# An attention layer on one core: scores handed over head by head, and the weighted values of two steps issued together with the denominators behind them

## The chip, the cores and the metric

The kernel runs on one core of a Trainium2 chip. The metric is the device time of one execution in microseconds (us). The five engines named below are PE (TensorE, matrix products), ACT (ScalarE), DVE (VectorE), POOL (GpSimd) and SP (SyncE, which here only issues transfers). PEld is the weight load of PE.

## The reference

One graph-attention layer over 8 batches of 2048 nodes with 256 features, 8 heads of 32 and a hidden width of 1024; all in float32.

```python
h = jnp.maximum(_layernorm(x), 0.0)
allowed = (adj > 0) | (jnp.swapaxes(adj, 1, 2) > 0) | eye
q, k, v = heads(h @ Wqkv.T + bqkv)
scores = jnp.einsum('bhqd,bhkd->bhqk', q * scale, k)
attn = softmax(jnp.where(allowed[:, None], scores, -inf))
ctx = jnp.einsum('bhqk,bhkd->bhqd', attn, v)
y = _layernorm(h + ctx @ Wo.T + bo, ln1_g, ln1_b)
z = _layernorm(y + relu(y @ W1.T + b1) @ W2.T + b2, ln2_g, ln2_b)
return x + z
```

## The kernel before, in words

The work is cut into 32 units, one for each batch and each block of `T` = 512 queries. A unit has `STEPS` = 32 steps: two groups of four heads (`HG` = 4), and in each group 16 tiles of 128 keys. There are 1024 steps in all. In a step:

- PE makes the scores of four heads (`scores`, L806), keys on the partitions and 512 queries along the row. Each head is one f16 product of 128x512. Two heads share one tile `slot` of two PSUM banks; there are two slots, so four banks, one a head. `scored` is raised once for two heads.
- ACT takes the exponential in place, two heads in one instruction of 128x1024 (L1117), and raises `exp_done`.
- DVE multiplies by the mask into `probs` in SBUF, two heads in one instruction (`masked_step`, L1210), and raises `masked`. When that is done, PE may write the slot again. `probs` holds `PR` = 4 steps.
- PE multiplies the probabilities by V (`weighted_values`, L837), `LAG` = 2 steps later. These products have only 32 columns of weights, so the four heads use the four column strips of the array and run side by side ("128*32" in the profile). An f32 product is two instructions in the trace, so a step has 8 of them.
- POOL adds the probabilities of two steps (`pair`, L1510), one instruction for two heads; for two groups of four steps it also adds two pairs (`quad`, L1517). PE then sums over the keys with a product with ones (`denominators`, L820), in the same four strips. `den_steps` says in which step that happens. It is 14 times in a unit.

Everything else of the layer is cut into pieces and put into the steps: projections and transposes of a chunk four units ahead (tags T, Q, K, V, N in `prep`), the turning of the mask (M, L753) for the next unit, and the output projection and the MLP of the unit before (A, B, C, D in `post`). A step has phases on PE: the scores of heads 0 and 1 and then pieces (phase 0), the scores of heads 2 and 3 and then pieces (phase 1), denominators and weighted values and then pieces (phase 2). The tables `PE_AT`, `ACT_AT`, `DVE_AT`, `POOL_AT` and `SP_AT` give each piece its step and phase by hand; on ACT and DVE phase 0 stands behind the first two heads and phase 1 behind the last two. The `_FIRST` tables are for unit 0. Each engine runs its own list strictly in that order. The pieces share two PSUM banks (`bank`).

The last four units have no chunk left to prepare, so there the T, Q, K, V and N pieces are missing and the places stay empty. After unit 31 the post-processing of the last unit stands alone.

Of the kernel before, what the change touches and what calls it, by code (L numbers as in the profile page):

```python
# [13 lines left out]
ALU = mybir.AluOpType  # L14
ACT = mybir.ActivationFunctionType
# [3 lines left out]
P = 128  # L19
# [3 lines left out]
HG = P // DH  # L23
# [28 lines left out]
PE_AT = {"T0": (0, 0), "T1": (0, 1), "Q0a": (1, 1), "Q0b": (1, 1), "Q1a": (2, 0), "M0": (2, 1), "Q1b": (3, 0),  # L52
# [9 lines left out]

ACT_AT = {"T0": (0, 0), "T1": (0, 1), "z_eps": (1, 0), "Q0": (1, 1), "sign0": (1, 1), "copy1": (2, 0),
# [6 lines left out]

DVE_AT = {"zs3": (0, 1), "z_agg": (0, 1), "M0": (2, 0), "turn1": (3, 0), "recip1": (3, 1), "scale1": (4, 0),
# [4 lines left out]

POOL_AT = {"z_pow": (0, 0), "diag0": (0, 0), "zg": (2, 0), "zo": (2, 0), "diag1": (2, 1), "res": (3, 0),
# [3 lines left out]

# [1535 lines left out]
```

## Time and profile before

| | |
|---|---|
| median of three runs | 4125.13 us (4123.25 to 4125.64) |
| the profiled execution's own time | 4124.25 us |
| span of that execution, first to last instruction | 4122.5 us |
| mean granted clock of TensorE | 0.991 |
| PE busy | 3942.1 us, 96% of the span |
| POOL, DVE, ACT busy | 3437.1, 3174.9 and 2983.6 us |

A busy share is a union of modelled durations, and matmuls overlap in the pipeline of the array. What a matmul costs is read from the distance between the starts of one row and the next in the timeline, not from the duration of a row.

### The profile page before, as it was taken

The numbers are of one execution on the slowest core, as the hardware profiler recorded it, in microseconds if no ns is written. First come the engines' busy times: TensorE is split into PE (matmuls) and PEld (weight loads), VectorE is DVE, ScalarE is ACT, GpSimd is POOL, SyncE is SP. The second block draws the span as 40 slices with busy tenths as digits, with TensorE's granted clock in tenths as the row PEclk, the third lists the DMA queues.
The fourth block names the chain that finished last, engine by engine and source line by source line (L and its number), as shares of the span: only waits on it lengthen the run. The fifth ranks groups of instructions, "written<-read, shape, count | busy, mean of one in ns | idle before, by whom it ended". The sixth has DMA issues, their size and how long they took to land.

```text
span 4122.5 us, 58699 instructions
## 1 busy us (share of the span) xinstructions
PE 3942.1 (96%) x22148; PEld 1581.5 (38%) x22148; DVE 3174.9 (77%) x3572; ACT 2983.6 (72%) x3650; POOL 3437.1 (83%) x1737
## 2 busy tenths in 40 slices
PE   6799999999999999999999999999999999999996
PEld 2234344334433334434334434334434334333323
DVE  3577878887878877877887878888787887877873
ACT  5577777777777777777777777777777777666762
POOL 4678888888888888888898888888888888888784
PEclk9899999999999999999999999999999999999998
DMA  7643355443644445344553335543354443533300
GB/s 217 209 133 113 98 160 152 129 127 113 162 125 123 133 130 167 106 120 123 163 154 113 110 115 155 163 123 117 105 160 146 127 128 107 160 88 97 92 21 16
DMA packets 441914, 525.77 MB, mean 128 GB/s; under 512 B 22304, under 2 KB 352032, under 8 KB 441632
## 3 DMA queue, kind: packets, MB, share of 16 engines
q1 hardware_dynamic: 441632, 522.02, 43.2%
q8 instruction: 176, 2.88, 0.3%
q14 instruction: 106, 0.87, 0.1%
HBM read 404.50 MB, written 117.44 MB: 127 GB/s over the span
## 4 chain that ended last, share of the span: by engine, by line
PE 75%; DVE 8%; ACT 7%; issue 5%; POOL 3%; DVEq 0%; DMA 0%; ACTq 0%; SPq 0%; POOLq 0%
PE slot L806 20%; PE ctx_ps L837 18%; PE bank L877 9%; PE bank L868 9%; PE den_ps L820 8%; DVE probs L1210 5%; ACT slot L1117 4%; PE bank L773 4%; PE bank L851 3%; DVE mask L1193 3%; PE bank L781 2%; ACT cols_sign L987 2%; POOL pairs L1510 2%; POOL pairs L1517 1%; ACT y L1054 1%
## 5 line engine op out<-in xcount | busy, mean ns | idle before, releaser
L1210 DVE TENSOR_TENSOR probs<-slot,mask 128x1024 f32<-128x1024 f32 x2048 | 2471.9, 1220 | 765.7 <-ACT slot L1117 685.3
L1510 POOL TENSOR_TENSOR pairs<-probs 128x1024 f32<-128x1024 f32 x1024 | 2401.5, 2366 | 519.6 <-DVE probs L1210 412.5
L1117 ACT ACTIVATE slot<-slot 128x1024 f32<-128x1024 f32 x2048 | 2059.6, 1011 | 1005.4 <-PE slot L806 994.6
L806 PE MATMUL slot<-q_stack,k_stack 128*128 128x512 f16 x4096 | 1224.2, 383 | 88.9 <-DVE probs L1210 86.6
L837 PE MATMUL ctx_ps<-probs,v_sb 128*32 128x512 f32 x8192 | 1083.1, 601 | 0.0
L806 PEld LDWEIGHTS slot<-q_stack,k_stack 128*128 128x128 f16 x4096 | 303.6, 97 | 1202.5 <-DVE probs L1210 867.8
L868 PE MATMUL bank<-yT,w_sb 128*128 128x512 f32 x1024 | 518.3, 600 | 1.0 <-ACT yT L1066 1.0
L877 PE MATMUL bank<-w_sb,mlp 128*128 128x256 f32 x2048 | 517.6, 384 | 0.0
L820 PE MATMUL den_ps<-pairs,ones 128*32 128x512 f32 x3584 | 473.4, 607 | 3.6 <-POOL pairs L1510 3.6
L877 PEld LDWEIGHTS bank<-w_sb,mlp 128*128 128x128 f32 x2048 | 381.4, 190 | 155.2 <-issue 53.3
L837 PEld LDWEIGHTS ctx_ps<-probs,v_sb 128*32 128x32 f32 x8192 | 204.3, 109 | 521.4 <-issue 510.3
L1193 DVE SCALAR_TENSOR_TENSOR mask<-adj_rows,bank 128x1024 uint8<-128x1024 int32 x256 | 310.0, 1211 | 42.1 <-POOL adj_rows L1455 25.1
L1517 POOL TENSOR_TENSOR pairs<-pairs 128x1024 f32<-128x1024 f32 x128 | 299.9, 2366 | 0.0
L987 ACT ACTIVATE cols_sign<-adj_cols,minus_half 128x1024 fp8e4<-128x1024 int32 x256 | 292.7, 1143 | 8.7 <-DMA adj_cols<-in_adj 8.7
L773 PE MATMUL bank<-mlp,wqkv_sb 128*128 128x512 f32 x496 | 248.9, 607 | 13.2 <-DVE mask L1193 6.9
L868 PEld LDWEIGHTS bank<-yT,w_sb 128*128 128x128 f32 x1024 | 190.0, 190 | 144.7 <-issue 89.7
L1075 ACT ACTIVATE mlp<-bank,mlp_bias 128x512 f32<-128x512 f32 x256 | 174.6, 682 | 10.8 <-PE bank L868 10.8
L781 PE MATMUL bank<-wqkv_sb,mlp 128*128 128x256 f32 x496 | 133.0, 395 | 5.7 <-DVE mask L1193 5.2
L851 PE MATMUL bank<-wo_sb,ctxT 128*128 128x256 f32 x512 | 130.0, 388 | 7.0 <-DVE ctxT L1234 7.0
L820 PEld LDWEIGHTS den_ps<-pairs,ones 128*32 128x32 f32 x3584 | 73.8, 108 | 163.0 <-issue 108.4
L773 PEld LDWEIGHTS bank<-mlp,wqkv_sb 128*128 128x128 f32 x496 | 93.0, 193 | 96.0 <-issue 60.6
L753 PE MATMUL bank<-ident,cols_sign 128*128 128x128 bf16 x1024 | 99.8, 220 | 16.6 <-POOL ident L1526 12.8
(105 smaller groups left out, 2321.5 us busy)
## 6 DMA issues: line engine op xcount, KB each, us to landing
adj_cols<-in_adj SPq DMA_DIRECT2D x256, 512.0 KB, 4.0
adj_rows<-in_adj SPq DMA_DIRECT2D x256, 512.0 KB, 4.5
qk_dram<-mlp SPq DMA_DIRECT2D x64, 512.0 KB, 4.5
q_stack<-qk_dram SPq DMA_DIRECT2D x256, 128.0 KB, 5.5
k_stack<-qk_dram SPq DMA_DIRECT2D x56, 512.0 KB, 7.6
yT<-in_x SPq DMA_DIRECT2D x33, 512.0 KB, 5.4
qk_dram<-mlp SPq DMA_DIRECT2D x64, 256.0 KB, 2.5
y<-h_dram SPq DMA_DIRECT2D x32, 512.0 KB, 4.6
```

What stands on the lines that cost most here:

```text
L773: mm = pe.matmul(use.tile[:], wqkv_sb[:, k, o * D + g * P:o * D + (g + 1) * P], place.hT[:, k, :], start=(k == 0), stop=(k == KD - 1))
L806: mm = pe.matmul(slots[half][:, e, :], k_stack[:, h, kt * P:(kt + 1) * P], q_stack[:, h, :], start=True, stop=True)
L820: mm = pe.matmul(den_ps[DH * j:DH * (j + 1), :], ones[:, 0:DH], pairs[:, m % 2, j, :], start=(k == begin), stop=(k == end - 1))
L837: mm = pe.matmul(ctx_ps[DH * j:DH * (j + 1), :], v_sb[:, kt, DH * h:DH * (h + 1)], probs[:, s % PR, j, :], start=(kt == 0), stop=(kt == KT ...
L868: mm = pe.matmul(use.tile[:], w1_sb[:, k, c * P:(c + 1) * P], yT[:, k, :], start=(k == 0), stop=(k == KD - 1))
L877: mm = pe.matmul(use.tile[:, 0:D], mlp[:, hidden(c), j * P:(j + 1) * P], w2_sb[:, c, :], start=(c == 0), stop=(c == FC - 1))
L987: act.activation(sign_bytes, adj_cols[:].rearrange("p j (k c) -> p j k c", c=P), ACT.Sign, bias=minus_half[:, 0:1], saturate=False).then_i ...
L1117: act.activation(slots[half][:], slots[half][:], ACT.Exp, scale=EXP_SCALE) \
L1193: dve.scalar_tensor_tensor(out=mask[:, at:at + PK, :], in0=adj_rows[:], scalar=0.0, in1=use.turned_signs(), op0=ALU.is_gt, op1=ALU.max).th ...
L1210: dve.tensor_tensor(probs[:, s % PR, 2 * half:2 * half + 2, :], slots[half][:], mask[:, at:at + 1, :].to_broadcast([P, 2, T]), ALU.mult).t ...
L1510: gp.tensor_tensor(pairs[:, m % 2, heads], probs[:, a, heads], probs[:, a + 1, heads], ALU.add) \
L1517: gp.tensor_tensor(pairs[:, 1, heads], pairs[:, 0, heads], pairs[:, 1, heads], ALU.add) \
```

## The change

The scores pass from PE to ACT to DVE and back one head at a time: four instructions of 128x512 a step on ACT and on DVE in place of two of 128x1024, and `scored`, `exp_done` and `masked` count heads. In phase 2 of an even step PE now issues no weighted values and no denominators. In phase 2 of an odd step it issues the weighted values of two steps, and then the denominators, whose step is one earlier than it was. The places in all five tables are set anew.

```diff
-            den_steps.setdefault(2 * m + 4, []).append(len(sums) - 1)
+            den_steps.setdefault(2 * m + 3, []).append(len(sums) - 1)
...
-            den_steps.setdefault(4 * r + 8, []).append(len(sums) - 1)
+            den_steps.setdefault(4 * r + 7, []).append(len(sums) - 1)
...
-                o = 2 * (n * STEPS + i) + half
-                wait(pe, masked, o - 1)
                 for e in range(2):
-                    h = HG * g + 2 * half + e
-                    mm = pe.matmul(slots[half][:, e, :], k_stack[:, h, kt * P:(kt + 1) * P], q_stack[:, h, :],
-                                   start=True, stop=True)
-                mm.then_inc(scored, 1)
+                    j = 2 * half + e
+
+                    wait(pe, masked, HG * (n * STEPS + i - 1) + j + 1)
+                    h = HG * g + j
+                    pe.matmul(slots[half][:, e, :], k_stack[:, h, kt * P:(kt + 1) * P], q_stack[:, h, :],
+                              start=True, stop=True).then_inc(scored, 1)
...
                         if phase == 2:
+                            if s % 2:
+                                for t in (s - LAG - 1, s - LAG):
+                                    if 0 <= t < UNITS * STEPS:
+                                        weighted_values(t)
                             for t in (i, i + STEPS):
                                 if 0 <= (s - t) // STEPS < UNITS:
                                     for k in den_steps.get(t, []):
                                         denominators((s - t) // STEPS, k)
-                            if 0 <= s - LAG < UNITS * STEPS:
-                                weighted_values(s - LAG)
...
-                            o = 2 * (n * STEPS + i) + half
-                            act.wait_ge(scored, o + 1)
-                            act.activation(slots[half][:], slots[half][:], ACT.Exp, scale=EXP_SCALE) \
-                                .then_inc(exp_done, 1)
+                            for e in range(2):
+                                act.wait_ge(scored, HG * (n * STEPS + i) + 2 * half + e + 1)
+                                act.activation(slots[half][:, e, :], slots[half][:, e, :], ACT.Exp, scale=EXP_SCALE) \
+                                    .then_inc(exp_done, 1)
...
-                dve.wait_ge(exp_done, 2 * s + half + 1)
                 at = (n % 2) * KT + i % KT
-                dve.tensor_tensor(probs[:, s % PR, 2 * half:2 * half + 2, :], slots[half][:],
-                                  mask[:, at:at + 1, :].to_broadcast([P, 2, T]), ALU.mult).then_inc(masked, 1)
+                for e in range(2):
+                    j = 2 * half + e
+                    dve.wait_ge(exp_done, HG * s + j + 1)
+                    dve.tensor_tensor(probs[:, s % PR, j, :], slots[half][:, e, :], mask[:, at, :], ALU.mult) \
+                        .then_inc(masked, 1)
...
-                gp.wait_ge(masked, 2 * (2 * m + 1) + half + 1)
+                gp.wait_ge(masked, HG * (2 * m + 1) + 2 * half + 2)
```

Of the tables two stretches are enough; a pair of numbers is (step, phase). They are from `PE_AT` and `DVE_AT`.

```diff
+         "B0": (12, 0), "B1": (12, 2), "C0a": (13, 0), "C0b": (13, 0), "C1a": (14, 1), "M3": (14, 1),
+         "C1b": (14, 2), "C2a": (15, 0), "C2b": (16, 1), "C3a": (16, 2), "C3b": (18, 0), "C4a": (18, 2),
...
+          "y0": (6, 0), "M1": (7, 0), "y1": (7, 0), "st01": (7, 1), "st23": (7, 1), "y_agg": (7, 1), "M2": (11, 0),
+          "M3": (14, 0), "xs01": (15, 1), "xs23": (16, 1), "turn0": (17, 1), "x_agg": (18, 0), "M4": (18, 1),
```

On PE, steps 13 to 15 of unit 1, before: L806 are scores, L868 the pieces C of the MLP, L753 the mask piece M3, L837 weighted values, L820 denominators.

```order
L868 MATMUL bank<-yT,w_sb 128x512 x2
L806 MATMUL slot<-q_stack,k_stack 128x512 x2
L837 MATMUL ctx_ps<-probs,v_sb 32x512 x4
L806 MATMUL slot<-q_stack,k_stack 128x512 x2
L868 MATMUL bank<-yT,w_sb 128x512
L753 MATMUL bank<-ident,cols_sign 128x128 x4
L806 MATMUL slot<-q_stack,k_stack 128x512 x2
L820 MATMUL den_ps<-pairs,ones 32x512 x4
L837 MATMUL ctx_ps<-probs,v_sb 32x512 x4
L806 MATMUL slot<-q_stack,k_stack 128x512 x2
L868 MATMUL bank<-yT,w_sb 128x512
L806 MATMUL slot<-q_stack,k_stack 128x512 x2
```

The same place after the change (the scores are L807 there).

```order
L868 MATMUL bank<-yT,w_sb 128x512 x2
L807 MATMUL slot<-q_stack,k_stack 128x512 x2
L837 MATMUL ctx_ps<-probs,v_sb 32x512 x8
L820 MATMUL den_ps<-pairs,ones 32x512 x4
L807 MATMUL slot<-q_stack,k_stack 128x512 x4
L868 MATMUL bank<-yT,w_sb 128x512
L753 MATMUL bank<-ident,cols_sign 128x128 x4
L868 MATMUL bank<-yT,w_sb 128x512
L807 MATMUL slot<-q_stack,k_stack 128x512 x2
L868 MATMUL bank<-yT,w_sb 128x512
L807 MATMUL slot<-q_stack,k_stack 128x512 x2
```

What moved: the strip products ("32x512") no longer stand between the scores of every step. They come in one block of twelve products behind the scores of the odd step, and pieces now stand between the scores of the even step and those of the odd one. Over the whole program the strip products form 514 such blocks, where they formed 1026.

On DVE, steps 5 to 7 of unit 1, before: L1210 are the mask products, L1260 adds the output projection to the residual, L1267 and L1182 are statistics, L1193 makes a piece of the mask.

```order
L1260 TENSOR_TENSOR y<-bank,y 128x512
L1210 TENSOR_TENSOR probs<-slot,mask 128x1024
L1267 BN_STATS y_stats<-y 128x6 x2
L1210 TENSOR_TENSOR probs<-slot,mask 128x1024 x2
L1193 SCALAR_TENSOR_TENSOR mask<-adj_rows,bank 128x1024
L1210 TENSOR_TENSOR probs<-slot,mask 128x1024
L1260 TENSOR_TENSOR y<-bank,y 128x512
L1210 TENSOR_TENSOR probs<-slot,mask 128x1024
L1267 BN_STATS y_stats<-y 128x6 x2
```

After, with the lines moved by four or by two.

```order
L1264 TENSOR_TENSOR y<-bank,y 128x512
L1214 TENSOR_TENSOR probs<-slot,mask 128x512 x4
L1195 SCALAR_TENSOR_TENSOR mask<-adj_rows,bank 128x1024
L1264 TENSOR_TENSOR y<-bank,y 128x512
L1214 TENSOR_TENSOR probs<-slot,mask 128x512 x2
L1271 BN_STATS y_stats<-y 128x6 x4
L1184 BN_AGGR y_mv<-y_stats 128x2 x4
```

What moved: the other work of DVE now stands together in the odd step, behind its second and its fourth head.

## Rows read from the trace of the kernel before

**Rows 1.** The page: busy time of each engine, its share and its instructions.

```profile
PE 3942.1 (96%) x22148; PEld 1581.5 (38%) x22148; DVE 3174.9 (77%) x3572; ACT 2983.6 (72%) x3650; POOL 3437.1 (83%) x1737
```

**Rows 2.** Windows of units 17, 29: us; PE, PEld, DVE, ACT, POOL busy.

```profile
2206.19:2329.21 123.02, 121.92 (x694) 49.25 (x692) 99.00 (x112) 93.06 (x114) 107.66 (x55) 1.00 0.40 121
...
3684.88:3805.50 120.62, 111.66 (x650) 41.83 (x649) 96.49 (x103) 82.65 (x96) 100.02 (x50) 1.00 0.31 93
```

**Rows 3.** Timeline of PE in unit 17: start, length, instructions.

```profile
2310.54 0.59 PE L806 MATMUL slot<-q_stack,k_stack 128*128 128x512 f16 x2
2310.97 1.03 PE L877 MATMUL bank<-w_sb,mlp 128*128 128x256 f32 x4
2311.93 1.06 PE L837 MATMUL ctx_ps<-probs,v_sb 128*32 128x512 f32 x8
2312.93 1.18 PE L806 MATMUL slot<-q_stack,k_stack 128*128 128x512 f16 x4
```

**Rows 4.** The same around the start of unit 18.

```profile
2325.63 0.39 PE L753 MATMUL bank<-ident,cols_sign 128*128 128x128 bf16 x4
2325.86 0.59 PE L806 MATMUL slot<-q_stack,k_stack 128*128 128x512 f16 x2
...
2330.51 0.60 PE L766 MATMUL bank<-ident,xh 128*128 128x128 f32 x4
2331.04 1.92 PE L820 MATMUL den_ps<-pairs,ones 128*32 128x512 f32 x16
2332.78 1.04 PE L837 MATMUL ctx_ps<-probs,v_sb 128*32 128x512 f32 x8
2333.75 1.04 PE L806 MATMUL slot<-q_stack,k_stack 128*128 128x512 f16 x4
...
2337.88 1.02 PE L773 MATMUL bank<-mlp,wqkv_sb 128*128 128x512 f32 x2
2338.74 0.59 PE L806 MATMUL slot<-q_stack,k_stack 128*128 128x512 f16 x2
```

**Rows 5.** Waits of PE in units 17 and 29: us, times, longest.

```profile
PE slot L806 <- DVE probs L1210: 1.1, 3, 0.4
...
PE slot L806 <- DVE probs L1210: 8.1, 11, 1.3
```

**Rows 6.** Timeline of all engines: a slot's way round.

```profile
2001.94 1.01 ACT L1117 ACTIVATE slot<-slot 128x1024 f32<-128x1024 f32 x1
...
2002.98 1.23 DVE L1210 TENSOR_TENSOR probs<-slot,mask 128x1024 f32<-128x1024 f32 x1 [0.58 <-ACT slot L1117]
...
2003.30 0.61 PE L806 MATMUL slot<-q_stack,k_stack 128*128 128x512 f16 x2
2003.95 1.01 ACT L1117 ACTIVATE slot<-slot 128x1024 f32<-128x1024 f32 x1
...
2004.26 0.60 PE L806 MATMUL slot<-q_stack,k_stack 128*128 128x512 f16 x2 [0.35 <-DVE probs L1210]
```

**Rows 7.** Timeline of unit 29: two in a row on POOL, DVE and ACT.

```profile
3708.53 4.70 POOL L1510 TENSOR_TENSOR pairs<-probs 128x1024 f32<-128x1024 f32 x2
...
3709.59 2.35 DVE L1210 TENSOR_TENSOR probs<-slot,mask 128x1024 f32<-128x1024 f32 x2 [0.18 <-ACT slot L1117]
...
3712.07 1.93 ACT L1117 ACTIVATE slot<-slot 128x1024 f32<-128x1024 f32 x2 [1.61 <-PE slot L806]
```

**Rows 8.** Groups by line and shape, whole span: busy us, mean ns, idle.

```profile
L1210 DVE TENSOR_TENSOR probs<-slot,mask 128x1024 f32<-128x1024 f32 x2048 | 2471.9, 1220 | 765.7 <-ACT slot L1117 685.3 <-POOL pairs L1510 30.9 <-DVE mask L1193 21.8
...
L1260 DVE TENSOR_TENSOR y<-bank,y 128x512 f32<-128x512 f32 x64 | 43.5, 679 | 4.1 <-PE bank L851 4.1
...
L1044 ACT ACTIVATE v_stage<-bank 128x512 f32<-128x512 f32 x56 | 33.2, 593 | 9.2 <-PE bank L781 5.7
```

**Rows 9.** Waits between POOL and PE, whole span: us, times, longest.

```profile
POOL pairs L1510 <- PE den_ps L820: 99.1, 42, 6.7
...
PEld den_ps L820 <- POOL pairs L1510: 45.1, 96, 4.5
```

More of the change, by code:

```diff
@@ L42 @@
 QUADS = {"pool": (5, 6), "dve": ()}
-PE_AT = {"T0": (0, 0), "T1": (0, 1), "Q0a": (1, 1), "Q0b": (1, 1), "Q1a": (2, 0), "M0": (2, 1), "Q1b": (3, 0),
[9 rows of a table removed]
-ACT_AT = {"T0": (0, 0), "T1": (0, 1), "z_eps": (1, 0), "Q0": (1, 1), "sign0": (1, 1), "copy1": (2, 0),
[6 rows of a table removed]
-DVE_AT = {"zs3": (0, 1), "z_agg": (0, 1), "M0": (2, 0), "turn1": (3, 0), "recip1": (3, 1), "scale1": (4, 0),
[4 rows of a table removed]
-POOL_AT = {"z_pow": (0, 0), "diag0": (0, 0), "zg": (2, 0), "zo": (2, 0), "diag1": (2, 1), "res": (3, 0),
[3 rows of a table removed]
-SP_AT = {"rows0": 0, "q1": 0, "k1_0": 0, "rows1": 2, "cols1": 3, "k1_1": 4, "k1_2": 4, "cols2": 6, "k1_3": 7,
[3 rows of a table removed]
+PE_AT = {"T0": (0, 2), "T1": (0, 2), "Q0a": (2, 0), "Q0b": (2, 0), "Q1a": (2, 1), "Q1b": (2, 1), "M0": (3, 1),
[9 rows of a table added]
+ACT_AT = {"sign0": (1, 0), "T0": (1, 1), "z_eps": (1, 1), "T1": (1, 1), "copy1": (1, 1), "Q0": (2, 0),
[6 rows of a table added]
+DVE_AT = {"zs3": (1, 0), "z_agg": (1, 0), "turn1": (1, 1), "recip1": (2, 0), "M0": (3, 0), "scale1": (3, 1),
[4 rows of a table added]
+POOL_AT = {"z_pow": (0, 0), "diag0": (0, 1), "zg": (1, 2), "diag1": (2, 1), "zo": (2, 2), "y_pow": (3, 2),
[3 rows of a table added]
+SP_AT = {"vg1": 0, "rows0": 0, "q1": 0, "cols1": 1, "k1_0": 1, "k1_1": 1, "k1_2": 1, "rows1": 2, "cols2": 7,
[3 rows of a table added]
 PE_FIRST = {"T0.2": (0, 2), "T1.2": (0, 2), "N.1": (0, 2), "K0a.2": (1, 0), "K0b.2": (1, 1), "K1a.2": (1, 1),
@@ L641, in _ @@
                         if tag == "q1" and u.att and n:
-                            sp.wait_ge(scored, 2 * n * STEPS)
+                            sp.wait_ge(scored, HG * n * STEPS)
                             load_q(n, 1)
@@ L689, in _ @@
                         elif tag == "q0" and n + 1 < UNITS:
-                            sp.wait_ge(scored, 2 * (n * STEPS + KT))
+                            sp.wait_ge(scored, HG * (n * STEPS + KT))
                             load_q(n + 1, 0)
@@ L826, in weighted_values @@
                 g, kt = divmod(i, KT)
-                pe.wait_ge(masked, 2 * s + 2)
+                pe.wait_ge(masked, HG * (s + 1))
                 if kt == 0:
```

48 rows, old and new, of tables (ACT_AT, DVE_AT, DVE_FIRST, PE_AT) are left out of this document.

## Prediction

> **What bounds the kernel now.** The page comes first. PE is busy for 3942 of 4122.5 us (96%), POOL 83%, DVE 77%, ACT 72% [rows 1]. A busy share of PE is a union of modelled lengths, so it says only that PE is the first suspect. The windows of single units come next. Unit 17 stands for the steady state (I set the window from its first score to the next unit's): it takes 123.0 us, of which DVE is busy 99.0, ACT 93.1 and POOL 107.7 [rows 2]. None of the three is full. The waits of one unit say the same: PE's matmul row waits for DVE only 1.1 us in all of unit 17 [rows 5]. So the unit is what PE has to issue, plus little. Unit 29, which has no chunk left to prepare, shows the second limit. PE is busy 10 us less (111.7), but the unit takes only 2.4 us less (120.6) [rows 2], and the waits of PE for DVE have grown to 8.1 us [rows 5]. The round of a slot, from PE to ACT to DVE and back, stands close behind PE.
>
> What PE issues in a unit is worked out from distances between starts. Two scores take 0.43 us [rows 3], so 128 take 27.5. A group of strip products (8 instructions) takes 0.87 when another follows it: 16 instructions took 1.74 [rows 4]. There are 32 groups of weighted values and 14 of denominators, 40.0 us. An f32 piece takes 0.86, from a projection (two instructions) to the next score [rows 4]. I count 48 pieces of that size in the table (C and D 16 each, Q and K 8, A and V 4 each), and take the four-instruction pieces of D, A and V as equal, since they stream as many columns: 41.3 us. The four transposes T and B are 0.43 each (0.53 ahead of the strips), the eight mask pieces 0.23 [rows 4], the norm piece N about 0.35 (an estimate between these two): 3.9 us. That makes 112.7 us.
>
> The rest is the **change of mode**. A four-instruction piece takes 0.86 ahead of a score, but 0.96 ahead of weighted values [rows 3], so entering the strips costs 0.10 us. Leaving them, the last group takes 1.00 in one row [rows 3] and 0.97 in another [rows 4] in place of 0.87, so 0.10 to 0.13. I take 0.10 and the lower part of the second, 0.11: a round trip is 0.21 us. Denominators ahead of weighted values share one trip. Of 32 trips a unit comes 6.7 us, and the sum is 119.4. The unit takes 123.0, so 3.6 us are waits.
>
> **The change part by part.** *Two steps' strip products together.* The trips per unit fall from 32 to 16, and the program from 1026 to 514 blocks. That saves 16 x 0.21 = 3.35 us a unit. Bounds: 16 x 0.19 = 3.0 and 16 x 0.23 = 3.7. No group of weighted values follows another in the trace of before. I price that seam as between two groups of denominators, nothing beyond 0.87, since both keep the strips. N still stands directly ahead of a block, so it costs no trip of its own.
>
> *One score, one wait, one signal.* 64 more signals and waits of PE a unit. Two scores that end in a signal and are followed by a piece take 0.43, twice a plain 0.215 [rows 3], so a signal costs nothing that I can see. Reading to 0.01 us bounds it at 64 x 0.01 = 0.6 us a unit. I take 0.
>
> The Trainium skill prices this otherwise: "TensorE: Matmul & The Clock Gate", section The cost: per-tile semaphore tail, gives 26.3 ns for each matmul that increments. By that figure, an estimate, 2048 more increments would cost 54 us. The sum by it would be 4092 us in place of the one below. It is a rule for products that run side by side; the scores run one behind the other.
>
> *One bank instead of two on DVE and ACT.* DVE at 128x512 from PSUM takes 0.68, at 128x1024 1.22 [rows 8]. Back to back it overlaps: two take 2.35, a pitch of 1.13 [rows 7]. Less the 0.54 between the two sizes, the pitch of one head is 0.59, say 0.60. ACT: 0.59 for one bank [rows 8], pitch 1.93 - 1.01 = 0.92 for two [rows 7], so 0.92 - 0.42 = 0.50 for one. A step costs DVE 2.40 in place of 2.26 and ACT 2.00 in place of 1.84. That is 4.5 us more a unit for DVE, 5 for ACT, beside 24 and 30 us of idle. It lies beside PE's work, so it costs nothing by itself; if that cover were gone, a DVE-bound unit would be 4.5 us longer.
>
> *The round of a slot.* Now, from scores to exponential is 0.65 (2003.30 to 2003.95), exponential 1.01, then 0.03, mask 1.23, then 0.05 to the next score [rows 6]: 2.97 us. For one head it becomes 0.65 - 0.22 = 0.43, then 0.59, 0.03, 0.68, 0.05: 1.78 us. Better for one head, but PE now leaves the scores for a block of 3 x 0.87 + 0.21 = 2.82 us in every second step. I count from the first score of an even step. The first head of the odd step can be scored at 1.78, its fourth at 1.78 + 3 x 0.60 = 3.58. Then come that score (0.22) and the block, and the next pair starts at 6.6. This is the **floor of a pair** set by DVE. PE needs (119.4 - 3.35) / 16 = 7.25 on average, so PE remains the bound by 0.65 a pair. (With no pieces in between, a pair that has fewer pieces than the floor needs waits for the difference.)
>
> That is checked in the new table. Ahead of the odd step's fourth score PE has seven scores, 1.51 us, so it needs 2.07 us of pieces there; ahead of the second it has five scores, 1.08 us, and that one may start at 2.38, so it needs 1.3. The pair of steps 0 and 1 has only T0 and T1, 0.87: it waits 1.2. Steps 6 and 12 have 0.87 ahead of the second score of the odd step: 0.4 each. Steps 14 and 15 have 2.8, but the mask piece M3 (1.13 at back-to-back pitch) stands on DVE in (14, 0), in the round itself: 0.4. Steps 16 and 17 have 1.72: 0.35. Steps 10 and 11 have 1.94: 0.15. Step 8 follows the crowd of step 7 on DVE, 4.1 us of y1, M1 and the statistics: about 0.2. Sum 3.1 us. I add 0.9 for what such a count misses, so 4.0 us of waits a unit against 3.6 now.
>
> *Denominators earlier.* They move from the front of step 2m+4 to the back of step 2m+3: a step (3.84) earlier but behind two groups (1.74), so 2.1 us less time for POOL. POOL's two additions take 4.70 [rows 7] and start about 1.25 us behind the odd step's fourth score. The denominators come a pair later (7.5) behind 0.3 + 1.74: 8.3 us after POOL can start, a slack of 3.6. The narrowest place is m = 5, where the residual sum and low_K (both of 128x1024, 2.1 to 2.4 us) stand ahead of the second half: the slack is nearly used up, under 0.5 us. I take no wait. In return POOL waits less for denominators, 99.1 us over the span now [rows 9], which shortens nothing while POOL is not the bound.
>
> *Places, and SP.* The order of SP's issues moves with them. All loads are prefetches, and DMA is at 0.40 in the window [rows 2]. I take 0, bounded by the ends of the range.
>
> **The sum.** A steady unit: -3.35 + 0.4 = -2.95 us, 27 times (units 1 to 27): -80. Units 28 to 31: their steps 0 to 11 sit at the floor, which goes from about 6.5 (two rounds of 2.97 with 0.43, 0.09 and two groups behind) to 6.6, so no gain there; ten pairs gain 0.21: -2 each, -8. Unit 0 and the tail wait for other things: -1. Together -87 on the profiled 4124.25: 4037. The median stands 0.9 higher: **4038 us**.
>
> **The rivals.** *The pair's floor becomes the bound (slower).* The time from DVE's last mask of one pair to the first of the next is 6.6 - 8 x 0.60 = 1.8 us. DVE has other work, 99.0 - 64 x 1.22 = 20.9 us a unit [rows 2, 8], 1.3 a pair. Standing in that gap it costs nothing. Outside, it lengthens the round: 6.6 + 1.3 = 7.9, 126.4 a unit, +3.4 x 31 = +105: 4230. The change is even at 123.0 / 16 = 7.69, when 1.1 of the 1.3 us stand outside. For it: the floor is near, and unit 29 shows how PE waits once pieces are missing. Against: in the table only y0, M3, x_agg, M5, N, D1 and recip1 stand behind the second head of an even step, 5 us a unit, 0.3 a pair.
>
> *POOL is late.* Each denominator now ends a block, and if POOL misses by 1 us in three of 16 pairs, that is 3 x 31 = 93 us: 4131, no gain. For it: 88% busy in a unit, and PE's weight row waited for it 45.1 us already, up to 4.5 at a time [rows 9]. Against: the slack counted above.
>
> *Signals cost.* 26 ns for 2048 of them, as rows do not show: about 4092.
>
> *The gain is larger.* If the handover by head also halves the waits (1.8 a unit), the unit gains 3.35 + 1.8 = 5.15, 27 times: 3985.
>
> *The trips stay.* If the cost belonged to each group and not to the mode, nothing would be saved: 4137. The 16 instructions in 1.74 speak against it [rows 4]; I give it no share of its own beside POOL's.
>
> **How the numbers follow.** The forecast 0.64, the larger gain 0.06, signals 0.10: faster 0.80. POOL late 0.08 (0.06 within 0.2%, 0.02 slower), DVE's floor 0.12: same 0.06, slower 0.14. A measurement of this kernel can tell about 0.2%, 8 us, from no change. The range goes from the larger gain (3985) to the signals' case and some 8 us of waits (4100), and leaves out POOL and DVE, 0.20.
>
> **What would show it.** In the trace after: a steady unit of about 120 us; 8 instructions of weighted values 0.87 ahead of others, 1.0 ahead of a score; two scores still 0.43; waits of PE for DVE of a few tenths, in steps 1, 7, 13, 15, 17; DVE's 512-wide mask about 0.68 long and its sum over the span up by 300 us; POOL's wait for denominators mostly gone. The prediction is wrong if PE waits over 1 us a pair for DVE or POOL, or if the seam between two groups of weighted values costs 0.1 us.

## The result, and the profile after

The changed kernel takes 4101.97 us (median of five, 4094.93 to 4102.95), the kernel before 4125.64 on the same chip: ratio 0.9942, 95% interval 0.9931 to 0.9953. It is faster by 24 us, where 87 were forecast. The profiled execution has a span of 4097.0 us against 4122.5.

The page after: busy time of the engines, and the groups that answer to the costly ones of before (line, busy us, mean ns, idle before and what ended it).

```profile
PE 3895.6 (95%) x22148; PEld 1673.4 (41%) x22148; DVE 3291.3 (80%) x5620; ACT 3074.8 (75%) x5698; POOL 3443.8 (84%) x1737
...
L1214 DVE TENSOR_TENSOR probs<-slot,mask 128x512 f32<-128x512 f32 x4096 | 2568.7, 682 | 656.9 <-ACT slot L1119 620.7
...
L1119 ACT ACTIVATE slot<-slot 128x512 f32<-128x512 f32 x4096 | 2156.7, 586 | 814.9 <-PE slot L807 808.6
L807 PE MATMUL slot<-q_stack,k_stack 128*128 128x512 f16 x4096 | 1230.4, 383 | 96.5 <-DVE probs L1214 88.3
```

The mask product of one head is 0.68 us and the exponential 0.59, as priced. DVE's busy time grew by 116 us, ACT's by 91, both beside PE.

Stretches of the changed kernel: unit 0, unit 17, unit 29, each from its first score to that of the next unit, then units 1 to 27 and units 28 to 30.

```profile
49.20:231.90 182.70, 130.49 (x666) 49.63 (x664) 105.87 (x174) 116.86 (x204) 108.51 (x56) 0.90 0.67 204
2189.20:2310.98 121.78, 119.88 (x697) 51.83 (x693) 102.67 (x176) 95.78 (x178) 107.54 (x55) 1.00 0.40 122
3657.31:3779.80 122.49, 113.47 (x652) 45.43 (x648) 100.12 (x167) 86.17 (x160) 99.97 (x50) 0.97 0.30 91
...
231.90:3533.37 3301.47, 3241.31 (x18689) 1400.89 (x18685) 2769.71 (x4712) 2582.46 (x4794) 2896.07 (x1453) 1.00 0.45 133
3533.37:3902.79 369.42, 341.42 (x1948) 136.10 (x1945) 300.45 (x499) 258.78 (x480) 299.41 (x148) 0.97 0.34 99
```

The same of before: unit 0; units 1 to 27; units 28 to 30.

```profile
47.40:228.34 180.94, 131.53 (x649) 46.30 (x648) 101.93 (x109) 112.02 (x136) 102.17 (x52) 0.89 0.66 203
...
228.34:3564.28 3335.94, 3294.99 (x18684) 1328.08 (x18685) 2671.95 (x2985) 2510.47 (x3070) 2894.21 (x1455) 1.00 0.45 132
3564.28:3927.37 363.09, 335.09 (x1946) 125.36 (x1945) 288.84 (x307) 247.95 (x288) 299.84 (x149) 1.00 0.35 100
```

Here is where the time came from and went. Units 1 to 27 gained 34.5 us (1.28 each, forecast 2.95). Unit 0 lost 1.8 and its start another 1.8. Units 28 to 30 lost 6.3, unit 29 alone 1.9 [rows 2]. The rest after the first score of unit 31 is 0.9 shorter. Together the span is 25.5 us shorter. PE's own busy time fell by 54 us in units 1 to 27, but the stretch by only 34.5. Waits took what lies between.

The last units also show a lower granted clock, 0.97 where it was 1.00 before. In unit 29 two places, behind PE's waits for DVE in steps 3 and 9, ran in part at the lower level of 1.2 GHz. The first row is a stretch around the first of them, the others are the weighted values of two steps: at the first place, at full clock (2.4 GHz), and at the second place.

```profile
3665.00:3677.00 12.00, 9.22 (x49) 3.12 (x52) 10.06 (x16) 9.31 (x19) 11.29 (x5) 0.86 0.16 45
```
```profile
3669.56 2.58 PE L837 MATMUL ctx_ps<-probs,v_sb 128*32 128x512 f32 x16
...
3676.93 1.92 PE L837 MATMUL ctx_ps<-probs,v_sb 128*32 128x512 f32 x16
...
3693.02 2.80 PE L837 MATMUL ctx_ps<-probs,v_sb 128*32 128x512 f32 x16
```

The two blocks lost 0.67 and 0.88 us. With what stands ahead of them (two scores took 1.00 us in place of 0.43 at the first place) I estimate 2.6 us in the unit, which is more than the 1.9 that it lost against before.

PE at the start of unit 17 shows both halves of the story.

```profile
2189.20 1.04 PE L807 MATMUL slot<-q_stack,k_stack 128*128 128x512 f16 x4
2190.07 1.04 PE L766 MATMUL bank<-ident,xh 128*128 128x128 f32 x8
2191.09 0.39 PE L807 MATMUL slot<-q_stack,k_stack 128*128 128x512 f16 x1
2191.68 0.39 PE L807 MATMUL slot<-q_stack,k_stack 128*128 128x512 f16 x1 [0.20 <-DVE probs L1214]
2192.28 0.39 PE L807 MATMUL slot<-q_stack,k_stack 128*128 128x512 f16 x1 [0.21 <-DVE probs L1214]
2192.88 0.39 PE L807 MATMUL slot<-q_stack,k_stack 128*128 128x512 f16 x1 [0.21 <-DVE probs L1214]
2193.20 1.92 PE L837 MATMUL ctx_ps<-probs,v_sb 128*32 128x512 f32 x16
2194.94 1.04 PE L820 MATMUL den_ps<-pairs,ones 128*32 128x512 f32 x8
2195.91 0.60 PE L807 MATMUL slot<-q_stack,k_stack 128*128 128x512 f16 x2
```

Here and below, pair 0 is steps 0 and 1 of a unit, timed from its first score to the first score of step 2, and likewise for the other pairs. Two groups of weighted values take 1.74 us, the denominators with the way out 0.97, so a block costs what was priced and the seam costs nothing. But the scores of the odd step come one by one, 0.60 us apart, at DVE's pitch. The pair of steps takes 6.71 us, its floor (forecast 6.6); PE's own work would be 5.42, as e2 below shows.

### The profile page after: what moved, and what is told of

It is laid out like the page before. It is cut to its first block, busy times and chain, and to the rows that moved or that the text cites. A ratio compares the mean times of both kernels' runs of the same rounds, so it can differ in the third digit from the quotient of the medians.

```text
span 4097.0 us, 62795 instructions
## 1 busy us (share of the span) xinstructions
PE 3895.6 (95%) x22148; PEld 1673.4 (41%) x22148; DVE 3291.3 (80%) x5620; ACT 3074.8 (75%) x5698; POOL 3443.8 (84%) x1737
## 3 DMA queue, kind: packets, MB, share of 16 engines
q14 instruction: 139, 1.13, 0.1%
## 4 chain that ended last, share of the span: by engine, by line
PE 66%; DVE 15%; ACT 9%; issue 4%; DMA 2%; POOL 2%; SPq 1%; DVEq 0%; POOLq 0%; ACTq 0%
PE ctx_ps L837 20%; PE slot L807 15%; DVE probs L1214 12%; PE bank L877 10%; PE den_ps L820 8%; ACT slot L1119 6%; PE bank L773 4%; PE bank L868 3%; PE bank L781 2%; DVE mask L1195 2%; PE bank L851 2%; ACT cols_sign L989 1%; DMA adj_cols<-in_adj 1%; POOL pairs L1514 1%; PE bank L753 1%
## 5 line engine op out<-in xcount | busy, mean ns | idle before, releaser
L1214 DVE TENSOR_TENSOR probs<-slot,mask 128x512 f32<-128x512 f32 x4096 | 2568.7, 682 | 656.9 <-ACT slot L1119 620.7
L1119 ACT ACTIVATE slot<-slot 128x512 f32<-128x512 f32 x4096 | 2156.7, 586 | 814.9 <-PE slot L807 808.6
L807 PE MATMUL slot<-q_stack,k_stack 128*128 128x512 f16 x4096 | 1230.4, 383 | 96.5 <-DVE probs L1214 88.3
L837 PE MATMUL ctx_ps<-probs,v_sb 128*32 128x512 f32 x8192 | 993.7, 603 | 0.0
L807 PEld LDWEIGHTS slot<-q_stack,k_stack 128*128 128x128 f16 x4096 | 356.4, 97 | 1115.3 <-DVE probs L1214 704.8
L868 PE MATMUL bank<-yT,w_sb 128*128 128x512 f32 x1024 | 510.1, 602 | 9.5 <-ACT yT L1068 1.2
L877 PE MATMUL bank<-w_sb,mlp 128*128 128x256 f32 x2048 | 495.3, 383 | 0.6 <-DVE mask L1195 0.4
L820 PE MATMUL den_ps<-pairs,ones 128*32 128x512 f32 x3584 | 463.0, 595 | 5.0 <-POOL pairs L1514 5.0
L837 PEld LDWEIGHTS ctx_ps<-probs,v_sb 128*32 128x32 f32 x8192 | 217.1, 109 | 450.4 <-issue 351.9
L868 PEld LDWEIGHTS bank<-yT,w_sb 128*128 128x128 f32 x1024 | 188.5, 191 | 138.8 <-issue 80.9
L820 PEld LDWEIGHTS den_ps<-pairs,ones 128*32 128x32 f32 x3584 | 116.3, 111 | 277.5 <-issue 265.0
L1020 ACT ACTIVATE mlp<-bank,qk_bias 128x512 f32<-128x512 f32 x128 | 88.7, 693 | 44.0 <-PE bank L773 43.7
```

The costliest lines, as they stand in the source:

```text
L807: pe.matmul(slots[half][:, e, :], k_stack[:, h, kt * P:(kt + 1) * P], q_stack[:, h, :], start=True, stop=True).then_inc(scored, 1)
L820: mm = pe.matmul(den_ps[DH * j:DH * (j + 1), :], ones[:, 0:DH], pairs[:, m % 2, j, :], start=(k == begin), stop=(k == end - 1))
L837: mm = pe.matmul(ctx_ps[DH * j:DH * (j + 1), :], v_sb[:, kt, DH * h:DH * (h + 1)], probs[:, s % PR, j, :], start=(kt == 0), stop=(kt == KT ...
L868: mm = pe.matmul(use.tile[:], w1_sb[:, k, c * P:(c + 1) * P], yT[:, k, :], start=(k == 0), stop=(k == KD - 1))
L877: mm = pe.matmul(use.tile[:, 0:D], mlp[:, hidden(c), j * P:(j + 1) * P], w2_sb[:, c, :], start=(c == 0), stop=(c == FC - 1))
L1119: act.activation(slots[half][:, e, :], slots[half][:, e, :], ACT.Exp, scale=EXP_SCALE) \
```

## The experiments

Each kernel was timed against the kernel before on the same chip, at 4123.6 to 4124.7 us.

**e1 and e2: what PE issues by itself.** Both kernels with a shortened round; left out are the exponential on three quarters of each row and the mask product on half of it.

```diff
+            dve.memset(probs[:], 1.0)
...
-  act.activation(slots[half][:, e, :], slots[half][:, e, :], ACT.Exp, scale=EXP_SCALE)
+  act.activation(slots[half][:, e, 0:T // 4], slots[half][:, e, 0:T // 4], ACT.Exp, scale=EXP_SCALE)
...
-  dve.tensor_tensor(probs[:, s % PR, j, :], slots[half][:, e, :], mask[:, at, :], ALU.mult)
+  dve.tensor_tensor(probs[:, s % PR, j, 0:T // 2], slots[half][:, e, 0:T // 2], mask[:, at, 0:T // 2], ALU.mult)
```

> The kernel before with its exponential on a quarter of each row and its mask product on half of it (the rest of probs is filled once with ones), so that the round PE-ACT-DVE-PE is about 1.3 us shorter and DVE has 40 us less a unit: the time left is what PE itself issues. Round theory: the 3.6 us of waits in a steady unit and the 8 us in the last four units go; a unit takes 119.4 to 120 us, the whole about 4010. If the waits are not the round's, it stays within 20 us of 4125.

> The same cut in the changed kernel. Round theory: the saved mode changes show undiluted, 16 x 0.20 us a unit less than in e1: a unit of 116 to 116.5 us, the whole 100 to 107 us below e1, about 3905. If the seam between two groups of weighted values or the single signals (26 ns each, 54 us in all) ate the gain, it is less than 60 us below e1.

Measured: e1 4008.6 us (ratio 0.9717, 0.9700 to 0.9733), e2 3936.7 (0.9545, 0.9529 to 0.9561), 72 us apart. Units 1 to 27 of e1, then of e2:

```profile
209.24:3480.49 3271.25, 3262.12 (x18688) 1348.91 (x18685) 1817.12 (x2985) 1450.04 (x3070) 2891.78 (x1456) 1.00 0.46 134
```
```profile
216.72:3404.30 3187.58, 3162.57 (x18689) 1414.41 (x18685) 1911.68 (x4712) 1585.16 (x4794) 2893.16 (x1453) 1.00 0.46 138
```

That is 121.16 and 118.06 us a unit: the 16 saved mode changes are worth 3.10 us, against 3.35 forecast, with 64 more signals a unit in the bargain. So the cost of the mode changes is real and is saved. The signals cost nothing visible: four scores with a signal each still take 0.87 us together (2189.20 to 2190.07 in the changed kernel). Both units are longer than the 119.4 to 120 and 116 to 116.5 that were expected, so either the sum of PE's work is a little short or a few waits stay with the shortened round. One stays for certain: in e2, steps 12 and 13 still take 7.90 us for about 7.14 of PE's work, because ACT's copies were not shortened. The sum over all units is smaller than expected because unit 0 and the ends of e2 are slower than those of e1. Against these two, the shortened round takes 2.4 us a unit off the kernel before (123.55) and 4.2 off the changed one (122.28). **The waits of the round grew by 1.8 us a unit; 0.4 was forecast.** e2's pair 0 shows that its scores no longer wait and that the pair takes 5.42 us:

```profile
2106.67 1.04 PE L807 MATMUL slot<-q_stack,k_stack 128*128 128x512 f16 x4
2107.54 1.04 PE L766 MATMUL bank<-ident,xh 128*128 128x128 f32 x8
2108.41 1.03 PE L807 MATMUL slot<-q_stack,k_stack 128*128 128x512 f16 x4
2109.37 1.92 PE L837 MATMUL ctx_ps<-probs,v_sb 128*32 128x512 f32 x16
2111.11 1.04 PE L820 MATMUL den_ps<-pairs,ones 128*32 128x512 f32 x8
2112.09 0.60 PE L807 MATMUL slot<-q_stack,k_stack 128*128 128x512 f16 x2
```

**e3: blocks and places of the changed kernel, two heads at a time.**

```diff
-  for e in range(2):
-      act.wait_ge(scored, HG * (n * STEPS + i) + 2 * half + e + 1)
-      act.activation(slots[half][:, e, :], slots[half][:, e, :], ACT.Exp, ...)
+  act.wait_ge(scored, 2 * (n * STEPS + i) + half + 1)
+  act.activation(slots[half][:], slots[half][:], ACT.Exp, ...)
```

> The changed kernel with two heads handed over at a time again (one signal, one exponential of 128x1024, one mask product for two heads); blocks and places stay. Round theory: the floor of a pair of steps is 2.97 + 1.13 + 0.53 + 2.72 = 7.35 us in place of 6.65, above PE's mean of 7.25, so the waits grow: a unit of 124 to 127 us, the whole 4170 to 4260. Theory that the smaller instructions of DVE and ACT eat the gain: without them the time falls below 4102, to about 4050.

Measured: 4348.96 us (1.0545, 1.0528 to 1.0563), slower than the round theory's range and far from the rival. Its pair 0 takes 7.45 us, from 2313.42 to 2320.87 (expected 7.35):

```profile
2313.42 0.61 PE L805 MATMUL slot<-q_stack,k_stack 128*128 128x512 f16 x2
...
2316.49 0.60 PE L805 MATMUL slot<-q_stack,k_stack 128*128 128x512 f16 x2 [0.62 <-DVE probs L1210]
2317.62 0.61 PE L805 MATMUL slot<-q_stack,k_stack 128*128 128x512 f16 x2 [0.53 <-DVE probs L1210]
2318.15 1.92 PE L836 MATMUL ctx_ps<-probs,v_sb 128*32 128x512 f32 x16
2319.89 1.04 PE L819 MATMUL den_ps<-pairs,ones 128*32 128x512 f32 x8
2320.87 0.39 PE L805 MATMUL slot<-q_stack,k_stack 128*128 128x512 f16 x1
```

So with the long block, handover by head, smaller instructions and all, is no loss but what makes the block bearable.

**e4: handover by head alone**, with the old tables (but for two entries of unit 0, below), the old `den_steps` and a block in every step.

```diff
+  wait(pe, masked, HG * (n * STEPS + i - 1) + j + 1)
+  pe.matmul(slots[half][:, e, :], ...).then_inc(scored, 1)
...
   if 0 <= s - LAG < UNITS * STEPS:
       weighted_values(s - LAG)
```

> The kernel before, its places and its block in every step, with scores, exponential, mask and their signals by head. Round theory: the floor of two steps falls from 6.5 to about 5.85 us, no mode change is saved, waits of a unit fall from 3.6 to 2: a unit of 121.5 us, the whole about 4075 to 4090. Theory of the smaller instructions: slower than before, about 4150, since DVE has 4.5 us and ACT 5 us more a unit.

Measured: 4062.09 us (0.9853, 0.9836 to 0.9869), 62 us below before and 40 below the changed kernel; more than expected. Units 1 to 27 and 28 to 30:

```profile
218.50:3510.17 3291.67, 3275.54 (x18689) 1345.13 (x18686) 2755.03 (x4713) 2607.24 (x4798) 2892.95 (x1456) 1.00 0.46 133
3510.17:3864.95 354.78, 336.91 (x1945) 128.33 (x1944) 298.53 (x498) 259.44 (x480) 299.43 (x149) 1.00 0.36 102
```

A steady unit takes 121.91 us, 0.75 more than e1's 121.16: with one-step blocks and handover by head hardly a wait is left. Unit 0 (170.5 us from first score to first score, against 180.9 before and 182.7 after) and the last units gain too. The gain in unit 0 is less certain than the rest. The execution that was profiled is the fastest of four (4056.41 us, the slowest 4068.29), and e15, which differs from e4 in unit 0 by one pair of steps, took 175.4 there. e4 also has two of the changed kernel's places in unit 0, `recip0` and `scale0` on DVE. So the 10 us of unit 0, of the 68 between the two profiled executions, can't be put down to the handover for certain. The floor of a pair without pieces is 5.83 us, from 3628.08 to 3633.91 (expected 5.85), although PE changes mode twice:

```profile
3628.08 1.22 PE L807 MATMUL slot<-q_stack,k_stack 128*128 128x512 f16 x4
3629.23 1.92 PE L820 MATMUL den_ps<-pairs,ones 128*32 128x512 f32 x16
3630.97 1.04 PE L837 MATMUL ctx_ps<-probs,v_sb 128*32 128x512 f32 x8
3631.94 1.04 PE L807 MATMUL slot<-q_stack,k_stack 128*128 128x512 f16 x4
3632.91 1.07 PE L837 MATMUL ctx_ps<-probs,v_sb 128*32 128x512 f32 x8
3633.91 0.39 PE L807 MATMUL slot<-q_stack,k_stack 128*128 128x512 f16 x1
```

**e9 and e10: which part of the round.** The changed kernel with only one of the two cuts of e2, the exponential (e9) or the mask product (e10).

> The changed kernel with its exponential on a quarter of each row (the mask product whole; probs filled once with ones): ACT's instruction 0.32 us shorter, DVE's rate unchanged. Round theory with DVE's pitch as the pacer: the floor of a pair falls only by the latency, 6.7 to 6.4 us, and ACT's other pieces in the round weigh less; about half of the distance to e2: 4020 us. If ACT's throughput is the pacer, nearly all of it: 3950.

> The changed kernel with its mask product on half of each row (the exponential whole): DVE 0.27 us a head shorter, then ACT's pitch of 0.50 us paces the four heads. Round theory: floor 3.05 + 1.5 + 3 x 0.50 = 6.05 us, waits of a unit from 5.7 to about 2: 3980 us. If DVE's rate is not in the path: within 20 us of 4102.

Measured: e9 4027.61 us (0.9766, 0.9750 to 0.9782), e10 3998.37 (0.9697, 0.9680 to 0.9713). Pair 0 takes 6.40 us in e9 (2157.33 to 2163.73) and 6.03 in e10 (2143.33 to 2149.36), where 6.4 and 6.05 were expected. The whole times came 8 and 18 us above the expected. In e9 the scores still come 0.60 us apart. Both halves of the round are in the path: ACT's by its length, DVE's by its rate.

```profile
2159.08 0.81 PE L807 MATMUL slot<-q_stack,k_stack 128*128 128x512 f16 x2
2160.10 0.39 PE L807 MATMUL slot<-q_stack,k_stack 128*128 128x512 f16 x1 [0.21 <-DVE probs L1214]
2160.70 0.39 PE L807 MATMUL slot<-q_stack,k_stack 128*128 128x512 f16 x1 [0.21 <-DVE probs L1214]
```

**e6 and e14: the old places.** e6 is the changed kernel with the tables of before; e14 is the kernel before with the blocks of two steps and the denominators behind them. Both keep the changed kernel's places of `recip0` and `scale0` in unit 0, as e4, e11, e12 and e15 do.

> The changed kernel with all places of before (scores by head and blocks of two steps stay). Round theory, by what stands ahead of the fourth score of the odd step in the old table: the pairs 0, 2, 6, 10, 18, 22 and 28 lack about 1 us each and 8, 16 a third, some 9 us of waits a unit: unit 125 us, the whole about 4190. Theory that the places hardly matter: within 20 us of 4102.

> The kernel before with nothing but the blocks of two steps and the denominators behind them (two heads a handover, old places). Round theory: floor of a pair 7.44 us as in e3, and few pieces ahead of the odd step's scores in the old table: slower than e6 (4378) by about what e3 is slower than the changed kernel, 250: some 4600 us. If handover does not matter with old places: about 4380.

Measured: e6 4378.02 us (1.0617, 1.0599 to 1.0635), e14 4825.72 (1.1701, 1.1681 to 1.1720). Both are 190 to 230 us slower than expected: the count of pieces ahead of the odd step's fourth score finds the direction, not the size. With blocks of two steps the new places are worth 276 us (4378 to 4102), and handover by head 448 (4826 to 4378).

**e5 and e13: one-step blocks at the new places.** In e5 the denominators went back to their old steps too; in e13 they stay at the end of the odd step and only the joining of the weighted values is undone.

> The changed kernel, scores by head and the new places, but with the block of strip products in every step again (and the denominators where they were). Round theory: PE issues 3.3 us a unit more, but the floor of two steps falls from 6.7 to about 5.9 us, under what PE issues in every pair but the first; waits of a unit 2 to 2.5 us, unit 121.5 to 122, and the first and last units gain as in e4: 4045 to 4070 us, faster than the changed kernel. Theory that the new places are what loses against e4: 4095 or more, while only the blocks differ from the changed kernel.

> The changed kernel with the weighted values of one step in every step again; scores by head, places, and the denominators behind the weighted values of the odd step stay. Round theory: the floor of a pair falls from 6.71 to about 5.85 us (pairs 0, 10 and 16 and the last units gain), PE issues 0.2 us more in each pair; where pieces wait for something else than the round (as at the start of a unit in e8) it may lose. Between 4090 and 4160 us. If the blocks alone are the loss of 40 us against e4: 4062.

Measured: e5 4700.19 us (1.1397, 1.1378 to 1.1416), e13 4265.05 (1.0341, 1.0324 to 1.0358). e13 lies outside both theories. For e5 the round theory (4045 to 4070) missed, and the other (4095 or more) held only in its direction. e5 is confounded: DVE's turn of the denominators stands in step 1 of the new table, but PE made the last sum in step 2 only, and DVE waited 247.1 us for it. e13 has the low floor (pair 0 of unit 29 is 5.90 us in place of 6.71) and still is 163 us slower than the changed kernel. Of the arrangements that were run, the new places suit only the blocks of two steps. So the 40 us between e4 and the changed kernel can't be given to the blocks or to the places alone. They belong to the two as a set.

**e7 and e8: two repairs of mine.** In e7, B0 and B1 go one step earlier, to take two copies of ACT out of the round. The first pair of lines is from `PE_AT`, the second from `ACT_AT`. e8 has that and joins two steps only in 12 of 16 pairs and not in unit 0 or the last four.

```diff
-         "B0": (12, 0), "B1": (12, 2), "C0a": (13, 0), "C0b": (13, 0), "C1a": (14, 1), "M3": (14, 1),
+         "B0": (11, 0), "B1": (11, 1), "C0a": (12, 2), "C0b": (13, 0), "C1a": (14, 1), "M3": (14, 1),
...
-          "V0": (10, 1), "high_K": (11, 0), "V1": (11, 0), "B0": (12, 0), "B1": (12, 0), "C0": (13, 1),
+          "V0": (10, 1), "high_K": (11, 0), "V1": (11, 0), "B0": (11, 1), "B1": (11, 1), "C0": (13, 1),
```

> The changed kernel with B0 and B1 (transposes of PE and their copies on ACT) one step earlier, so that ACT's two copies stand in the gap of the block of step 11 and no longer ahead of the exponentials of heads 2 and 3 of step 12, and C0a in (12, 2). Round theory: pairs 10 and 12 take 7.4 + 6.75 in place of 6.71 + 8.03 us, 0.6 a unit, -19 us: 4083. If ACT's copies are not what those pairs wait for: same as the changed kernel, within 6 us.

> e7, and the block of two steps only where PE has enough pieces: blocks of one step in unit 0, in the last four units, and in the pairs 0, 10, 12 and 16 of the others. Round theory: against e7 -0.8 + 0.1 us a unit in pair 0 and the like, -18; unit 0 as in e4, -12; the last units as in e4, -15: about 4040 us, faster than e4 (4062). If only the number of mode changes counts, it is slower than the changed kernel, about 4125.

Measured: e7 4214.24 us (1.0223, 1.0206 to 1.0240), e8 4220.35 (1.0234, 1.0217 to 1.0251). In e7 steps 12 and 13 fell from 8.03 to 6.81 us. Of the 1.22 us, 0.87 is the work of B0 and B1 that left these steps, and about 0.35 is waiting that went with ACT's copies. But steps 10 and 11 rose from 6.71 to 10.34 us in unit 17. B0 now stands right behind M2, and the row of waits says that it waits for DVE, whose mask piece reads the bank that M2 fills:

```profile
PE bank L860 <- DVE mask L1195: 82.6, 30, 2.9
```

Unit 17 is one of the mild cases. In 20 of the units 1 to 27 the same two steps take 11.7 to 12.0 us. In unit 16 they take 11.98 at a granted clock of 0.86, in unit 17 10.34 at 1.00; the wait of B0 is as long in both (2.74 and 2.73 us), but in unit 16 part of the work behind it ran at 1.2 GHz. On the mean of the 27 units (11.53) the clock is 1.2 us of the loss.

e8 has this fault too, so its time is no test of the blocks against the changed kernel. Beside e7 it tells one thing: with a block in each of steps 0 and 1, pair 0 fell from 6.71 to 5.86 us, but pair 1 behind it rose from 8.25 to 9.77. What pair 1 then waits for was not followed.

**e11, e12 and e15: joining in e4, where there is work to cover it.** Five, eight and one of the 16 pairs of steps: `DOUBLE` holds the pairs 2, 6, 10, 12 and 13 in e11, also 4, 7 and 8 in e12, and only 13 in e15.

```diff
+  joined = i // 2 in DOUBLE and u.att
+  if joined and i % 2:
+      weighted_values(s - LAG - 1)
+      weighted_values(s - LAG)
```

> e4 (scores by head, old places, a block in every step) with the strip products of two steps joined only in the five pairs of steps of a unit where at least 2.07 us of pieces stand ahead of the fourth score of the odd step: steps 4, 12, 20, 24, 26 and the ones behind them. Round theory: 5 x 0.20 us a unit saved and little waited for: about 25 us below e4, 4037. If joining always costs more than it saves: above 4062.

> e11 with three more pairs joined, steps 8, 14 and 16, where 1.72 to 1.94 us of pieces stand there, 0.1 to 0.35 too few. Round theory: their saved 0.2 and their waits cancel, so as e11 within 10 us. If the count of mode changes is what matters: 20 us below e11.

> e4 with the strip products joined only in steps 26 and 27 of each unit, where no denominators stand and 2.8 us of pieces are ahead of the odd step's fourth score. Round theory and e11's 7.36 against 7.61 us: -0.25 x 31 = -8 us, 4054. If any joining shifts later pieces to a wait: 4062 or more.

Measured: e11 4204.24 us (1.0187, 1.0170 to 1.0204), e12 4224.97 (1.0245, 1.0228 to 1.0262), e15 4056.91 (0.9833, 0.9817 to 0.9850). In e11 only steps 26 and 27 gained, 7.61 to 7.36 us. Steps 12 and 13 lost 0.9 us and steps 20 and 21 0.8, and the three pairs that e12 adds lost 0.2 to 0.6 each. Steps 4 and 5 went from 8.62 to 11.99 in unit 17. The block of step 4 had covered the way to the scaled context. Without it PE is there 1.1 us early and waits, and ACT has nothing for 3.95 us:

```profile
2271.37 3.54 PE L852 MATMUL bank<-wo_sb,ctxT 128*128 128x256 f32 x8 [1.11 <-DVE ctxT L1241]
...
2274.71 0.75 PE L808 MATMUL slot<-q_stack,k_stack 128*128 128x512 f16 x2
...
2275.27 0.58 ACT L1122 ACTIVATE slot<-slot 128x512 f32<-128x512 f32 x1 [3.95 <-PE slot L808]
```

Half of that loss is the clock. In unit 19 the wait is the same, the granted clock is 1.00 where unit 17 has 0.86, and the eight products take 1.97 us in place of 3.54:

```profile
2525.78 1.97 PE L852 MATMUL bank<-wo_sb,ctxT 128*128 128x256 f32 x8 [1.12 <-DVE ctxT L1241]
```

There steps 4 and 5 take 10.30 us. 20 of the 27 units are like unit 17, 7 like unit 19.

The denominators came a step later behind the joined pairs of e11, and POOL's wait for them rose from 101.2 us in e4 to 358.8. e15 keeps the one pair that gained: 0.25 us in each unit as expected, and a median 5 us below e4's, though its interval (0.9817 to 0.9850) overlaps e4's, so whether it is faster than e4 is not shown.

## Why the prediction was wrong

The direction was right; the gain was 24 us and not 87, and the time lies outside the range.

*The mode changes* were sized nearly right: 3.10 us a unit (e1, e2) against 3.35, 7 us less in 27 units. The seam between two groups of weighted values is free, as forecast (1.74 us for two).

*The signals.* The Trainium skill's tail of 26.3 ns an increment ("TensorE: Matmul & The Clock Gate", The cost: per-tile semaphore tail) would have brought the time to 4092, nearer to the result, but for another reason than the one at work. Scores one behind the other show no such cost: four of them, each with its signal, take 0.87 us, and with 64 more signals a unit e2 is still 3.10 us below e1.

*The floor of a pair* was sized right: 6.71 us against 6.6, and with the parts of the round changed 7.45, 6.40, 6.03 and 5.83 where 7.35, 6.4, 6.05 and 5.85 were expected. The floor before was sized wrong: steps 0 and 1 of unit 29 take 6.98 us there, not 6.5.

*The waits in a steady unit* are the step that failed. The term "4.0 us of waits a unit against 3.6 now", +0.4, measured +1.8 (4.2 against 2.4, by e2 and e1): about 38 us in 27 units. Two things went wrong in it. The 3.6 was what the sum of PE's work left over, and only 2.4 of it goes when the round is shortened. So the kernel before lost less to its round than I took it to. And the 4.0 was too low. Set against the prediction's own sum of PE's work (119.4 and 116.05), unit 17 has 3.6 us left over before and 5.7 after (121.78 - 116.05), again about 2 us more.

The places named do wait: unit 17's pair 0 takes 1.29 us more than in e2 (forecast 1.2), steps 6 and 7 0.54 (0.4), steps 14 and 15 0.45 (0.4), steps 16 and 17 0.45 (0.35). Part of what was left out is ACT. I checked PE's and DVE's tables against the round and not ACT's. In steps 12 and 13 its two copies of B stand between the exponentials of heads 1 and 2; the changed kernel:

```profile
2235.51 1.45 ACT L1068 ACTIVATE yT<-bank,b1n_cols,g_cols 128x512 f32<-128x512 f32 x2
2236.00 0.39 PE L807 MATMUL slot<-q_stack,k_stack 128*128 128x512 f16 x1
2236.60 0.39 PE L807 MATMUL slot<-q_stack,k_stack 128*128 128x512 f16 x1 [0.21 <-DVE probs L1214]
2236.84 1.58 ACT L1119 ACTIVATE slot<-slot 128x512 f32<-128x512 f32 x3
```

The scores of heads 2 and 3 were issued from 2234.99, their exponentials began at 2236.84, and the pair took 8.03 us for 7.14 us of PE's work: 0.9 where 0.4 was counted. e2 still has most of this wait (7.90 us), so it is not in the 1.8. Steps 18 to 23, for which I had counted no wait, take 0.2 to 0.4 us a pair more than in e2. Which of their pieces is at fault was not tested, so for that part the cause stays open.

*The first and the last units* were forecast at -9 us together and measured +9 (+1.8, +1.8, +6.3, -0.9). I held that steps 0 to 11 of the last units sit at a floor of 6.5 a pair before and 6.6 after, and that the ten pairs behind them gain 2 us. In unit 29 the six pairs of steps 0 to 11 take 44.3 us before and 46.0 after, so on both sides most are above the floor, and the ten others gained nothing (76.3 and 76.5). The prediction has no term for the clock: by the estimate above, its drop costs 2.6 us of the unit, more than the whole loss, so the longer waits alone would have left these units about even. Unit 0 keeps a table made for one-step blocks; what its 1.8 us are was not followed. e4 shows what the last units could have had: 354.8 us for units 28 to 30, at a granted clock of 1.00.

*The rivals.* None came true as told. The pair's floor did not become the bound of the mean pair, but of enough pairs to take most of the gain. POOL was not late: PE's matmul row waited 5.0 us for it in the whole span. The larger gain from the handover was there, 62 us by itself (e4), and I gave it 0.06. It does not show in the sum, since the same change spent it on the longer blocks and their places. Neither sign that I had named as proof of an error came: the wait is about 0.36 us a pair (5.7 / 16), not over 1, and the seam is free. A limit of 1 us a pair was far too wide to catch an error of 1.7 us a unit.

## What to carry to other kernels

Joining work to save a fixed cost on the bound engine lengthens the time in which that engine feeds nobody. Work out the round (its floor) with all engines' lists laid against it, and compare it pair by pair, not by the mean. Price the parts of a change apart: here handover by head alone (with two small moves in unit 0) gives 62 us, and the joined blocks with their places give 40 back. Look at the granted clock of the same stretch in both kernels before a loss is put down to waits alone. A block that seems only to cost a drain may also be what covers the next piece's wait.

## What the runs showed of the hardware

Entering and leaving the column strips costs about 0.2 us together (3.10 us for 16 trips by e1 and e2, and 0.25 for the one trip that e15 saves in steps 26 and 27). Two instructions of 128x512 on DVE cost little more than one of 128x1024 when they follow back to back: 0.60 us from one to the next, against 1.13 for the large one. On ACT it is 0.50 against 0.92 (three exponentials in 1.58 us, of 0.59 each). PE's clock can drop behind a wait that is no longer than its neighbour's: steps 4 and 5 of e11 ran at a granted clock of 0.86 in unit 17 and 1.00 in unit 19 with the same wait of 1.1 us, and took 11.99 and 10.30 us.
